# Eight groups of four heads behind an opening of four heads, with the weight unpacking split in two

## The chip, the cores and the metric

The kernel runs on one NeuronCore of one Trainium2 chip. The metric is device time in microseconds from one launch to its end, as a median of several runs; one further execution is profiled. The engines are TensorE (PE; its weight loads are shown as PEld), VectorE (DVE), ScalarE (ACT), GpSimd (POOL) and SyncE (SP), which here issues most DMAs. Each runs its own instructions in program order, and they wait for each other on semaphores.

## What is computed

```python
def reference(x, ctx_2048, g_xattn, g_ffn, ssm_kernel, D, gate_up_packed, gate_up_scales, down_packed, down_scales):
    # x, ctx: (16, 256, 512); 32 heads of 8 channels
    # attention: per head the outer product of ctx with itself over its 8 channels, convolved along
    # the 512 positions with the head's taps (plus D times itself), contracted with layernorm(x)
    x = x + tanh(g_xattn[0]) * attention(ctx, ctx, layernorm(x), ssm_kernel, D)
    # feed-forward: weights are 4-bit floats with one fp16 scale for 128 inputs
    h = silu(gate) * up          # gate, up = layernorm(x) @ w_gu, 512 -> 2 * 1408
    y = h @ w_down               # 1408 -> 512
    return x + tanh(g_ffn[0]) * y / sqrt(mean(y * y) + 1e-6)
```

## The kernel before

A head is 8 channels of all 16 batches: 128 rows of 512 positions. For each head the kernel makes statistics of x and ctx (`stats`, VectorE), scales and turns ctx and x to columns (`turn_c`, `turn_q` on TensorE, `take_c`, `take_q` on ScalarE; from head 8 on they come as columns by DMA instead and POOL scales them), multiplies channel pairs (`pairs`, POOL), splits them into two fp16 parts (`pairs_high` ScalarE, `pairs_low` POOL), and convolves them with a Toeplitz matrix of the taps in four blocks of positions n = 0 to 3 (`conv`, 6 (n + 1) matmuls of 288 columns). VectorE multiplies a block's result by the query columns (`weigh`, three operations into z). The products of a block are then added up in one of two ways: `gather` (18 TensorE matmuls by the identity into y_sum, then a copy by ScalarE, `take_sums`), or `sum` (one VectorE reduction, `sum_terms`). `turn_out` turns the sums back, `add_attention` adds them to x with new moments, and `normalise`, `turn_x`, `x_high` and `x_low` make the two fp16 parts of the feed-forward input.

The feed-forward net works on groups of heads. `gate_up_step` multiplies a tile of 128 outputs by one of four input parts, two matmuls each; ScalarE rescales the bank after each part (`rescale`), and `silu`, `make_h`, `h_high` and `h_low` make h. A group has 22 tiles. `down` multiplies h by the down weights, 33 matmuls of 512 columns a head; `square_y`, `y_scalars` and `finish` make the output row block.

The order of work is written out by ticks. Each tile has 4 ticks and a group 88; `place` puts each stage of each head at a tick, and every engine walks the ticks and takes its own stages in that order. A head's window is 22 ticks; its `add_attention` and what follows stand in the next head's window. A group's downs run in the 88 ticks of the next group, and the heads that a group needs are worked on in the group ahead of it.

Ahead of the ticks stands the opening, written out by hand for each engine. Before the change it holds heads 0 and 1, both by `gather`, with convolutions alternating between two pairs of PSUM banks (of which gate_up later needs one), and VectorE unpacks all six batches of gate weights there. The first two groups have two heads each (256 columns to a matmul), the other seven four heads (512 columns): nine groups. Heads 2 and 3 have wide windows in group 0, in which VectorE also unpacks the three batches of down weights (`unpack` and `down_weights`, lines 1049 to 1131); heads 4 to 7 run in group 1. SP has store_scales and spread_scales, which bring the scales of the down weights to all partitions, at ticks 0 and 8.

## Time and profile before

| | us |
|---|---|
| median of 3 runs | 958.16 (957.37 to 958.84) |
| the profiled execution, its own time | 957.33 |
| its span, first to last instruction | 955.5 |
| TensorE busy in the span | 856.6 (90%) |
| VectorE, ScalarE, GpSimd busy | 628.8, 605.1, 641.2 |
| mean granted TensorE clock | 0.978 of full |

First gate_up matmul of each group, in us from the start of the span: 72.3, 153.5, 242.4, 339.8, 442.0, 544.2, 646.3, 748.5 and 846.0. The rows further down are read as follows: a stage is a stretch of the span (from:to, then its length) with the busy time of each engine, the granted clock of TensorE as a share of full, the share in which the DMA engines were busy and what they moved in GB/s; a timeline row gives an instruction's start and duration, and in square brackets how long its engine had been idle and on whom it waited; a row of groups collects alike instructions. Durations of matmuls overlap, so the start of the next one tells what one takes.

### The profile page before, as it was taken

What the parts mean: (1) busy time and instruction counts of PE and PEld (TensorE: products, weight loads), DVE (VectorE), ACT (ScalarE), POOL (GpSimd) and SP (SyncE); (2) the same over time, 40 slices, a digit from 0 to 9 for tenths busy, and PEclk for the clock granted to TensorE, in tenths of its full rate; (3) what the DMA queues carried; (4) which work ended last, traced back from release to release, by engine and by line L of the source; (5) the groups of instructions that cost most, each with busy time, mean ns of one, the idle gap of its engine ahead of it and who ended that gap; (6) DMA issues with size and microseconds to landing.
All of it is one profiled execution on the core that took longest, in us unless ns stands there. A gap on an engine that the chain in (4) does not pass through costs nothing.

```text
span 955.5 us, 14357 instructions
## 1 busy us (share of the span) xinstructions
PE 856.6 (90%) x5026; PEld 494.9 (52%) x5026; DVE 628.8 (66%) x1265; ACT 605.1 (63%) x1044; POOL 641.2 (67%) x656
## 2 busy tenths in 40 slices
PE   2966757799899899999999999999999999999997
PEld 1854435566455455555555555555555555543343
DVE  6787887787776777767677777777767766521110
ACT  3235666666766766777667676666677666677740
POOL 6544435568888888888888788878887897122221
PEclk9987898999999999999999999999999999999999
DMA  5103101144443434443333343433344320000001
GB/s 168 50 25 90 34 12 34 34 80 91 90 80 89 89 80 90 90 91 90 70 79 84 63 77 91 88 88 87 90 90 89 90 69 12 12 12 12 22 13 43
DMA packets 80119, 64.16 MB, mean 67 GB/s; under 512 B 51312, under 2 KB 61168, under 8 KB 79920
## 3 DMA queue, kind: packets, MB, share of 16 engines
q1 hardware_dynamic: 79040, 61.06, 28.1%
q10 hardware_dynamic: 1008, 2.20, 0.7%
q8 instruction: 40, 0.66, 0.4%
q14 instruction: 31, 0.25, 0.1%
HBM read 54.71 MB, written 8.53 MB: 66 GB/s over the span
## 4 chain that ended last, share of the span: by engine, by line
PE 66%; DVE 13%; ACT 9%; issue 5%; POOL 5%; DMA 1%; ACTq 0%; POOLq 0%; DVEq 0%
PE conv L544 17%; PE gate_up L565 12%; PE gate_up L567 11%; PE y_sum L594 6%; PE y_sum L595 6%; PE y_sum L593 6%; ACT gate_up L724 3%; ACT pair_hi L692 3%; DVE o_cols L1005 2%; POOL pair L829 2%; DVE z L986 2%; PE turn_a L490 2%; DVE z L989 2%; PE turn_b L490 1%; PE gate_up L544 1%
## 5 line engine op out<-in xcount | busy, mean ns | idle before, releaser
L724 ACT ACTIVATE gate_up<-gate_up,step_scale 128x512 f32<-128x512 f32 (+1 forms) x594 | 356.1, 615 | 197.7 <-PE gate_up L567 193.9
L565 PE MATMUL gate_up<-xn_cols,w_gu 128*128 128x512 f16 (+1 forms) x792 | 283.2, 360 | 36.2 <-ACT gate_up L724 17.8
L567 PE MATMUL gate_up<-xn_cols,w_gu 128*128 128x512 f16 (+1 forms) x792 | 282.2, 359 | 0.0
L544 PE MATMUL conv<-pair_hi,t_in 128*128 128x288 f16 x1232 | 255.8, 290 | 20.5 <-DVE z L994 16.4
L1005 DVE TENSOR_REDUCE o_cols<-z 128x128 f32<-128x1280 f32 x120 | 178.3, 1486 | 3.0
L544 PEld LDWEIGHTS conv<-pair_hi,t_in 128*128 128x128 f16 x1232 | 120.6, 99 | 98.8 <-DVE z L994 23.3
L1038 DVE SCALAR_TENSOR_TENSOR silu_g<-gate_up,step_scale,silu_g 128x512 f32<-128x512 f32 (+1 forms) x99 | 68.2, 688 | 136.9 <-PE gate_up L567 135.0
L829 POOL TENSOR_TENSOR pair<-c_cols 128x1024 f32<-128x1024 f32 x64 | 144.2, 2253 | 20.6 <-ACT c_cols L676 17.1
L855 POOL TENSOR_TENSOR pair_lo<-pair,pair_hi 128x1152 f16<-128x1152 f32 x64 | 151.9, 2387 | 0.9 <-ACT pair_hi L692 0.7
L565 PEld LDWEIGHTS gate_up<-xn_cols,w_gu 128*128 128x128 f16 x792 | 78.0, 98 | 125.4 <-ACT gate_up L724 52.5
L986 DVE TENSOR_TENSOR z<-conv,q_cols 128x512 f32<-128x512 f32 x124 | 85.3, 688 | 81.1 <-PE conv L544 80.4
L544 PE MATMUL conv<-pair_lo,t_in 128*128 128x288 f16 x616 | 128.2, 290 | 0.0
L887 POOL TENSOR_TENSOR h_even<-silu_g,h_even 128x512 f16<-128x512 f32 (+1 forms) x55 | 58.4, 1061 | 88.1 <-ACT h_even L732 87.8
L567 PEld LDWEIGHTS gate_up<-xn_cols,w_gu 128*128 128x128 f16 x792 | 78.4, 99 | 48.0
L714 ACT ACTIVATE silu_g<-gate_up,step_scale 128x512 f32<-128x512 f32 (+1 forms) x99 | 63.6, 643 | 43.9 <-PE gate_up L567 40.4
L692 ACT ACTIVATE pair_hi<-pair 128x1152 f16<-128x1152 f32 x64 | 74.3, 1162 | 7.4 <-POOL pair L831 7.3
L544 PEld LDWEIGHTS conv<-pair_lo,t_in 128*128 128x128 f16 x616 | 61.2, 99 | 16.3
L887 POOL TENSOR_TENSOR h_odd<-silu_g,packed_gu 128x512 f16<-128x512 f32 x33 | 38.3, 1159 | 44.8 <-ACT packed_gu L732 44.5
L989 DVE TENSOR_TENSOR z<-conv,q_cols 128x384 f32<-128x384 f32 x124 | 68.1, 549 | 0.0
L593 PE MATMUL y_sum<-w_dn,h_even 128*128 128x512 f16 x165 | 62.5, 379 | 0.0
L594 PE MATMUL y_sum<-w_dn,h_even 128*128 128x512 f16 x165 | 62.5, 379 | 0.0
L595 PE MATMUL y_sum<-w_dn,h_even 128*128 128x512 f16 x165 | 62.5, 379 | 0.0
(148 smaller groups left out, 1180.7 us busy)
## 6 DMA issues: line engine op xcount, KB each, us to landing
c_cols<-ctx_columns SPq DMA_DIRECT2D x24, 384.0 KB, 4.9
q_cols<-x_columns SPq DMA_DIRECT2D x24, 384.0 KB, 6.0
c_in<-ctx SPq DMA_DIRECT2D x64, 128.0 KB
t_in<-toeplitz_taps SPq DMA_DIRECT2D x32, 256.0 KB, 6.1
out<-x SPq DMA_DIRECT2D x64, 128.0 KB
x_in<-x SPq DMA_DIRECT2D x62, 128.0 KB
col_factors<-factor_rows SPq DMA_DIRECT2D x12, 192.0 KB, 5.0
more_factors<-factor_rows SPq DMA_DIRECT2D x12, 192.0 KB, 5.1
```

What stands on the lines that cost most here:

```text
L544: mm = pe.matmul(conv_home(head, n)[:, half, 0:PAIRS], w, m[:, head % 2, 2 * b + half, :], start=(b == 0 and part == 0 and m is pair_hi), ...
L565: pe.matmul(bank, w, xn_cols[:, g % 2, 0, k, columns(g)], start=(k == 0), stop=False, skip_group_check=(k > 0))
L567: mm = pe.matmul(bank, w, xn_cols[:, g % 2, 1, k, columns(g)], start=False, stop=True, skip_group_check=(k > 0))
L593: pe.matmul(bank, h_at(g, 0, c, rows), w_dn[:, 0, c, :], start=(c == 0), stop=False)
L594: pe.matmul(bank, h_at(g, 0, c, rows), w_dn[:, 1, c, :], start=False, stop=False)
L595: mm = pe.matmul(bank, h_at(g, 1, c, rows), w_dn[:, 0, c, :], start=False, stop=(c == IC - 1))
L692: act.activation(pair_hi[:, head % 2, 4 * n:4 * n + 4, :], pair32[:, 4 * n:4 * n + 4, :], ACT.Copy).then_inc(pairs_hi, 1)
L724: act.activation(bank, bank, ACT.Copy, scale=step_scale[:, k, up * IC + u:up * IC + u + 1]).then_inc(step_scaled, 1)
L829: pool.tensor_tensor(pair32[:, g, 0:4 * HALF].rearrange("p g (d c) -> p g d c", d=4), spread(first, 0, 4), spread(first, 8, 4), ALU.mult). ...
L855: pool.tensor_tensor(pair_lo[:, head % 2, g, :], pair32[:, g, :], pair_hi[:, head % 2, g, :], ALU.subtract).then_inc(pairs_lo, 1)
L986: dve.tensor_tensor(spread(first[:, :, 0:HALF], 2 * (HALF + 8), 4), spread(y, HALF, 4), spread(ql, 0, 4), ALU.mult).then_inc(z_filled, 1)
L1005: dve.tensor_reduce(o_cols[:, head % 2, n, :].rearrange("p (g c) -> p g c", g=2), z[:, n % 2].rearrange("p g (s c) w -> p g c s w", s=SLOT ...
```

## The change

All groups have four heads, so there are eight. The opening holds four heads (`OPEN`), all by `gather` and all on the two alternating banks, and its order is skewed: the first convolution of a head stands ahead of the last gather of the head before, and `turn_out`, `turn_x` and `normalise` of a head stand in the middle of the next. The ticks begin at -10 with head 4. Unpacking is cut into two steps, `..._bits` (masks and shifts) and `..._values` (the final shift and the scaling), which stand between the weighings of the opening. Gate batches 4 and 5 and down batch 2 come behind the opening, at ticks 24, 44 and 8. The scratch of the gate batches lies in two slots of x1, that of the down batches with the packed words in the second half of h_even. The down weights count on their own semaphore (`dn_scaled`). SP issues the loads of heads 3 to 6 and the storing and spreading of the down scales in the opening. The diff, cut to its core:

```diff
--- before
+++ after
-SIZES = [2, 2] + [QUAD] * ((HEADS - QUAD) // QUAD)
-GROUPS = len(SIZES)
-FIRST_HEAD = [sum(SIZES[:g]) for g in range(GROUPS + 1)]
-GROUP_OF = [g for g in range(GROUPS) for _ in range(SIZES[g])]
+GROUPS = HEADS // QUAD
 X1_SLOTS = 9
 
-EARLY = 2
+
+OPEN = QUAD
+EARLY = OPEN
...
-WINDOWS = [None, None, 0, 34] + [GROUP_TICKS * (2 + n // QUAD) - 10 - (QUAD - n % QUAD) * HEAD_TICKS
-                                 for n in range(HEADS - QUAD)]
-WINDOWS.append(WINDOWS[-1] + HEAD_TICKS)
+WINDOWS = [GROUP_TICKS * (n // QUAD) - 10 - (QUAD - n % QUAD) * HEAD_TICKS for n in range(HEADS + 1)]
...
-for _n in range(2, HEADS + 1):
-    _wide = WINDOWS[_n + 1] - WINDOWS[_n] if _n < HEADS else HEAD_TICKS
+for _n in range(OPEN, HEADS + 1):
     _stages = (WINDOW + (TURNING if _n + 1 < TURNED else LOADING)
                + (LOADING_AHEAD if _n + 2 >= TURNED else []))
     for _at, _stage, _shift, *_rest in sorted(_stages, key=lambda stage: stage[0]):
         _own = _n + _shift
-        if _own < EARLY and _stage == "sum":
-            _stage = "gather"
-        if _own < HEADS and (_shift >= 0 or _n > 2):
-            place(WINDOWS[_n] + _at * _wide // HEAD_TICKS, _stage, _own, *_rest)
+        if _own < HEADS and (_stage, _own, _rest) != ("conv", OPEN, [0, 0]):
+            place(WINDOWS[_n] + _at, _stage, _own, *_rest)
...
-DOWN_AT = {40: 0, 56: 1, 72: 2}
+DOWN_AT = {8: 2}
+GATE_AT = {24: 4, 44: 5}
 for _tick, _batch in DOWN_AT.items():
-    place(_tick, "unpack_down", _batch)
-place(0, "store_scales")
-place(8, "spread_scales")
+    place(_tick, "down_bits", _batch)
+    place(_tick + 3, "down_values", _batch)
+for _tick, _batch in GATE_AT.items():
+    place(_tick, "gate_bits", _batch)
+    place(_tick + 2, "gate_values", _batch)
...
+        gate_size, gate_sign = x1[:, X1_SLOTS - 2, :].bitcast(I32), x1[:, X1_SLOTS - 1, :].bitcast(I32)
+        spare = even_words[:, 2 * GW - DW - 6 * DN - 2 * DN:2 * GW]
+        packed_dn = spare[:, 0:DW]
+        sizes = [spare[:, DW + n * DN:DW + (n + 1) * DN] for n in (0, 1)]
+        signs = [spare[:, DW + n * DN:DW + (n + 1) * DN] for n in (2, 3)]
+        unpacked = spare[:, DW + 4 * DN:DW + 8 * DN]
...
-            return conv_banks[n % 2 if head < 2 else 0]
+            return conv_banks[n % 2 if head < OPEN else 0]
...
+            store_scales()
+            load_taps(3)
+            load_c(5)
+            load_x(sp, 5)
+            spread_scales()
+            load_taps(4)
+            load_c(6)
+            load_x(sp, 6)
+            for tick in range(FIRST_TICK, LAST_TICK):
...
-                    wait(pe, z_filled, (head * LB + n - (head < 2)) * 3)
+                    wait(pe, z_filled, (head * LB + n - (head < OPEN)) * 3)
...
+            for head in range(OPEN):
+                conv(head, 0, 0)
+                if head > 0:
+                    gather(head - 1, 3)
+                if head == 1:
+                    pe.wait_ge(peaks_wide, 2)
+                    pe.transpose(turn_b[:, P:P + 32], peaks_row[:, 0:P], ident[0:32, 0:32]).then_inc(peaks_turned, 1)
+                for b in range(2):
+                    conv(head, 1, b)
+                turn_c(head + 1)
+                gather(head, 0)
+                if head > 0:
+                    turn_out(head - 1)
+                for b in range(3):
+                    conv(head, 2, b)
+                gather(head, 1)
+                if head == 1:
+                    pe.wait_ge(w_small, 3)
+                turn_q(head + 1)
+                for b in range(LB):
+                    conv(head, 3, b)
+                if head == 0:
+                    pe.wait_ge(q_cols_ready, 4)
+                    pe.wait_ge(w_small, 2)
+                    pe.transpose(turn_b[0:32, 0:P], peaks_at[:, :], ident[:, :]).then_inc(peaks_turned, 1)
+                else:
+                    turn_x(head - 1)
+                gather(head, 2)
+            conv(OPEN, 0, 0)
+            gather(OPEN - 1, 3)
+            turn_out(OPEN - 1)
...
+            for head in range(OPEN):
+                if head > 0:
+                    scale_rows(head + 1)
+                    take_sums(head - 1, 3)
+                make_q(head + 1)
+                take_c(head + 1)
+                take_sums(head, 0)
+                if head > 0:
+                    normalise(head - 1)
+                take_sums(head, 1)
+                take_q(head + 1)
+                pairs_high(head + 1, 0)
+                if head > 0:
+                    x_high(head - 1)
+                pairs_high(head + 1, 1)
+                take_sums(head, 2)
+            take_sums(OPEN - 1, 3)
...
+            for head in range(2, OPEN + 1):
+                pairs(head, 0)
+                pairs(head, 1)
+                norm_scalars(head - 2)
+                pairs_low(head, 0)
+                q_scalars(head + 1)
+                attention_factor(head + 1)
+                pairs_low(head, 1)
...
-            gate_weights(1)
+            gate_bits(1)
+            gate_values(1)
             weigh(1, 0)
-            add_attention(0)
 
             peaks, powers, recips = (const[:, n:n + 2] for n in (PEAK_W, POW_W, REC_W))
             dve.wait_ge(peaks_turned, 2)
             dve.tensor_scalar(peaks, turn_b[:, P:P + 2], 2.0 ** -24, None, ALU.max).then_inc(w_small, 1)
-            weigh(1, 1)
+            stats(3)
             dve.wait_ge(w_small, 3)
             dve.tensor_scalar(powers.bitcast(I32), peaks.bitcast(I32), 0x7F800000, None,
                               ALU.bitwise_and).then_inc(w_small, 1)
+            weigh(1, 1)
             dve.wait_ge(w_small, 4)
             dve.reciprocal(recips, powers).then_inc(w_small, 1)
-            gate_weights(2)
-            weigh(1, 2)
+            add_attention(0)
             dve.wait_ge(w_small, 5)
             dve.tensor_scalar(col(NORM_D), col(REC_D), 2.0 ** 14, None, ALU.mult).then_inc(w_small, 1)
             dve.tensor_scalar(col(H_S), col(REC_W), col(REC_W), 2.0 ** -18, ALU.mult, ALU.mult).then_inc(w_small, 1)
             dve.tensor_scalar(col(INV), col(REC_W), col(REC_W), col(REC_D), ALU.mult, ALU.mult).then_inc(w_small, 1)
-            x_low(0)
-            weigh(1, 3)
+            weigh(1, 2)
             dve.wait_ge(w_small, 8)
             dve.tensor_scalar(col(INV2), col(INV), 2.0 ** -10, None, ALU.mult).then_inc(w_small, 1)
             dve.tensor_scalar(step_scale[:, LB - 1, IC:GU], gate_s[:, LB - 1, IC:GU], col(H_S), None,
                               ALU.mult).then_inc(step_ready, 1)
-            gate_weights(3)
-            add_attention(1)
             dve.wait_ge(w_small, 9)
             dve.tensor_scalar(col(EPS3), col(INV2), col(INV2), RMS_EPS, ALU.mult, ALU.mult).then_inc(w_small, 1)
-            gate_weights(4)
+            split_scales()
+            weigh(1, 3)
+            x_low(0)
+            gate_bits(2)
+            dve.wait_ge(w_small, 10)
+
+            weigh(2, 0)
+            gate_values(2)
+            weigh(2, 1)
+            add_attention(1)
+            stats(4)
+            weigh(2, 2)
+            gate_bits(3)
+            weigh(2, 3)
             x_low(1)
-            stats(3)
-            gate_weights(5)
-            split_scales()
-            dve.wait_ge(w_small, 10)
-            for tick in range(LAST_TICK):
+            gate_values(3)
+
+            weigh(3, 0)
+            down_bits(0)
+            weigh(3, 1)
+            add_attention(2)
+            stats(5)
+            weigh(3, 2)
+            down_values(0)
+            weigh(3, 3)
+            x_low(2)
+            down_bits(1)
+            down_values(1)
...
```

Here `down_bits` and `down_values`, `gate_bits` and `gate_values` are the old instructions in two functions each: four masks or shifts and two ORs, then four shifts and the products with the scales for a down batch; a shift, two masks and an OR, then two shifts and a scaling for a gate batch.

## Rows read from the trace of the kernel before

**Rows 1.** Stages: length, then busy (count) of PE, PEld, DVE, ACT, POOL; PEclk.

```profile
20.20:39.60 19.40, 19.03 (x138) 16.20 (x139) 14.36 (x36) 4.62 (x8) 14.36 (x12) 1.00 0.33 113
39.60:60.30 20.70, 18.36 (x151) 15.82 (x148) 17.86 (x42) 6.35 (x14) 8.78 (x11) 1.00 0.14 39
60.30:72.30 12.00, 3.15 (x14) 2.02 (x14) 11.63 (x22) 2.77 (x4) 4.38 (x4) 0.63 0.00 0
72.30:153.40 81.10, 54.83 (x362) 36.54 (x362) 65.23 (x153) 48.57 (x110) 34.49 (x43) 0.84 0.18 44
153.40:242.40 89.00, 74.33 (x535) 51.34 (x534) 68.48 (x144) 58.70 (x126) 64.27 (x68) 0.98 0.30 61
242.40:339.80 97.40, 87.46 (x514) 49.39 (x514) 71.73 (x143) 67.77 (x109) 82.66 (x81) 1.00 0.41 86
339.80:442.00 102.20, 100.38 (x580) 56.70 (x580) 71.93 (x143) 70.51 (x113) 85.08 (x85) 1.00 0.39 82
```

**Rows 2.** Timeline of TensorE, opening: start, duration, line, operation, count.

```profile
44.71 2.21 PE L521 MATMUL y_sum<-z,ident 128*128 128x128 f32 x18
...
46.75 0.41 PE L544 MATMUL conv<-pair_hi,t_in 128*128 128x288 f16 x2
47.00 0.41 PE L544 MATMUL conv<-pair_lo,t_in 128*128 128x288 f16 x2
...
72.35 0.39 PE L565 MATMUL gate_up<-xn_cols,w_gu 128*128 128x256 f16 x1 [1.63 <-DVE xn_cols L1029]
```

**Rows 3.** Timeline of TensorE in a stage with four heads of everything.

```profile
460.36 0.60 PE L490 MATMUL turn_b<-ident,xn_rows 128*128 128x128 f32 x4
460.80 0.38 PE L593 MATMUL y_sum<-w_dn,packed_gu 128*128 128x512 f16 x1
461.01 0.38 PE L594 MATMUL y_sum<-w_dn,packed_gu 128*128 128x512 f16 x1
```

**Rows 4.** Groups by line and shape: count, busy us, mean ns, idle before.

```profile
L1005 DVE TENSOR_REDUCE o_cols<-z 128x128 f32<-128x1280 f32 x120 | 178.3, 1486 | 3.0
...
L1038 DVE SCALAR_TENSOR_TENSOR silu_g<-gate_up,step_scale,silu_g 128x512 f32<-128x512 f32 x77 | 57.6, 748 | 120.1 <-PE gate_up L567 118.3 <-issue 1.8
...
L1038 DVE SCALAR_TENSOR_TENSOR silu_g<-gate_up,step_scale,silu_g 128x256 f32<-128x256 f32 x22 | 10.6, 480 | 16.8 <-PE gate_up L567 16.7
```

**Rows 5.** Timeline of VectorE, opening and first half group.

```profile
38.75 0.42 DVE L1089 TENSOR_SCALAR packed_gu<-packed_gu 64x512 int32<-64x512 int32 x1
...
42.14 0.68 DVE L986 TENSOR_TENSOR z<-conv,q_cols 128x512 f32<-128x512 f32 x1
...
43.40 0.74 DVE L1014 SCALAR_TENSOR_TENSOR x<-turn_a,head_small,x_in 128x512 f32<-128x512 f32 x1
...
45.32 0.15 DVE L1212 TENSOR_SCALAR const<-turn_b 128x2 f32<-128x2 f32 x1
...
71.61 0.68 DVE L1029 TENSOR_TENSOR xn_cols<-turn_b,xn_cols 128x512 f16<-128x512 f32 x1
...
74.30 0.29 DVE L1089 TENSOR_SCALAR packed_gu<-packed_gu 64x256 int32<-64x256 int32 x1
...
107.32 0.28 DVE L1061 TENSOR_SCALAR h_even<-h_even 128x256 int32<-128x256 int32 x1
...
112.00 0.48 DVE L1038 SCALAR_TENSOR_TENSOR silu_g<-gate_up,step_scale,silu_g 128x256 f32<-128x256 f32 x1
```

**Rows 6.** Timeline of GpSimd and VectorE around 59 us.

```profile
58.67 2.56 POOL L855 TENSOR_TENSOR pair_lo<-pair,pair_hi 128x1152 f16<-128x1152 f32 x1
...
59.03 2.49 DVE L1091 TENSOR_SCALAR h_even<-packed_gu 128x512 int32<-128x512 int32 x1
```

**Rows 7.** Timeline of TensorE, second half group: two turns of finished heads.

```profile
162.67 0.63 PE L490 MATMUL turn_a<-ident,o_cols 128*128 128x128 f32 x4 [1.70 <-DVE o_cols L1005]
...
205.92 0.63 PE L490 MATMUL turn_a<-ident,o_cols 128*128 128x128 f32 x4 [0.31 <-DVE o_cols L1005]
```

**Rows 8.** DMA issues by line: count, KB each, median us from issue to landing.

```profile
h_odd<-dn_rows SPq DMA_DIRECT2D x1, 256.0 KB, 7.1
```

More of the change, by code:

```diff
@@ L631, in _ @@
-            for b in range(LB):
-                conv(1, 3, b)
-            turn_q(2)
-            gather(1, 2)
-            gather(1, 3)
-            turn_out(1)
-            turn_x(1)
-            for tick in range(LAST_TICK):
+            for head in range(OPEN):
[26 more added lines that the diff above has]
+                gather(head, 2)
@@ L639, in _ @@
+            conv(OPEN, 0, 0)
+            gather(OPEN - 1, 3)
+            turn_out(OPEN - 1)
+            for tick in range(FIRST_TICK, LAST_TICK):
                 step = STEPS.get(tick)
@@ L1036, in make_h @@
                 dve.wait_ge(silu_done, pair + 1)
-                rows = silu_g[:, pair % 2, columns(g)]
+                rows = silu_g[:, pair % 2, :]
                 dve.scalar_tensor_tensor(rows, tile_bank(g, 2 * u + 1), step_scale[:, LB - 1, IC + u:IC + u + 1], rows,
@@ L1068, in unpack, with down_values @@
                 bits[0] += 6
[L1069 removed]
+            def down_values(batch):
+                t0, count = DOWN_BATCHES[batch]
+                n = TB * L // 4
+                words = unpacked[:, 0:4 * n].rearrange("p (t k e j) -> p t k e j", t=TB, k=2, e=2)
                 for odd in range(2):
```

215 lines of the change are left out of this document (71 added, 144 removed).

## Prediction

> **What bounds the kernel now.** I read first the busy time of each engine stage by stage, because the share over the whole span (TensorE 90%) averages stages with different limits. The cuts are where TensorE's first gate_up matmul of a group starts. [rows 1] is that view: TensorE is busy for 100.38 of 102.2 us in the first stage with four heads of everything (339.8 to 442.0), and the 513.5 us after it (the span is 955.5) repeat that stage until the convolutions run out. Ahead of 339.8 us it isn't full: 87.46 of 97.4, 74.33 of 89.0, 54.83 of 81.1 and 3.15 of 12.0. So the end is set by TensorE's own work from 339.8 us on, and by chains through VectorE ahead of it.
>
> What TensorE needs at the full level follows from the starts of neighbouring matmuls, not from their durations, which overlap. In [rows 2] two 288-column convolution matmuls take 0.25 us, a gather of 18 matmuls takes 2.04 us (44.71 to 46.75); in [rows 3] a turn of four transposes takes 0.44 us and a 512-column matmul 0.21 us. A head's convolution is 60 matmuls: 7.5 us. A steady group needs 176 x 0.215 = 37.8 (gate_up), 4 x 7.5 = 30.0, 132 x 0.215 = 28.4 (down) and 8 turns, 3.5: 99.7 of its 102.2 us. That is the check that TensorE bounds it.
>
> **Same columns, one stage fewer.** The two half groups run 2 x 176 gate_up matmuls of 256 columns, the new first group 176 of 512: the columns are the same. Nothing after the second full group changes: the last 955.5 - 339.8 = 615.7 us move forward as they are, with the same convolutions, downs and tail. What changes is the 339.8 us ahead of them, in which TensorE needs 12 x 7.5 (convolutions) + 8 x 2.04 (gathers) + 2 x 37.8 (gate_up) + 28.4 (downs) + 40 x 0.44 (turns) = 228 us, and now 244 us, because heads 2 and 3 are summed by eight gathers (8 x 2.04 = 16.3 us) instead of eight VectorE reductions (mean 1486 ns each [rows 4]). The gain has to come out of the other 112 us, in which TensorE there stands still or runs slowly. The sum goes stage by stage.
>
> **First head.** It ends at 39.6 us [rows 1]; only the turn of the second head's context moves behind its first convolutions. ScalarE, which takes it, is busy for 4.62 of those 19.4 us. I add 0.9: 40.5 us.
>
> **Heads 1 to 3 of the opening.** TensorE needs per head 7.5 + 4 x 2.04 + 4 x 0.44 = 17.4 us. VectorE needs [rows 5] 4 x 1.26 (weigh, 42.14 to 43.40), 1.92 (attention added and its moments, 43.40 to 45.32), 2.69 (x_low and stats, 71.61 to 74.30): 9.6 us; with two gate batches at 3.39 (38.75 to 42.14) 16.4 us. One batch op can stand behind a POOL op: the bit op of 59.03 took 2.49 us, where the seven ops of the batch from 38.75 to 42.14 took 0.48 us each in the mean, and it ended soon after the POOL op of 58.67 (2.56 us) [rows 6]. A block is priced at 2.0 us; with one or two VectorE needs 18.4 to 20.4. The nearest measured head is the second one of before, with two gate batches too: 20.7 us, TensorE busy for 18.36 and VectorE for 17.86. I take 20.0, 20.5 and 20.5: 61 us, to 101.5. Bounds: 3 x 17.4 = 52 (TensorE never waits) and 3 x 24 = 72 (VectorE with four blocks in each head). The new order asks for conv(h+1, 0) ahead of the last gather, so POOL's pairs of the next head must be in time: 2 x (pair and pair_lo) is some 10 us in a head of 20, behind the attention moments of the head before; it fits with about 2 us to spare, and costs nothing unless a head falls under 18 us.
>
> **The gap before the first gate_up.** Before it is 12.0 us [rows 1], of which TensorE waits for VectorE's queue (the gate_up of 72.35 waited on xn_cols [rows 2]). Now VectorE has, between its last weigh of head 3 and x_low(3): x_low 0.6, a down batch 4.7 (107.32 to 112.00 [rows 5]) with one block of 2.0, attention 1.9, two weighs 2.5, stats 2.1, two reductions 2.9, x_low 0.6: 17.4 us, of which some 1.4 run while TensorE ends head 3. I take 16: 117.5 us. Bounds 12 (as before) and 21 (two more blocks).
>
> **First group with four heads.** It has no downs. TensorE needs 37.8 + 30 + 16 turns at 0.44 = 74.8 us; VectorE 68.48 [rows 1] + 11 x (0.748 - 0.480) for wider products (line 1038 by shape [rows 4]) + 3.4 + 2.2 + 4.7 for two gate batches (the second has half the columns; 2.2 is between half of 3.4 and all of it) and a down batch = 81.7. No engine is full, and the pace is that of the chain convolution, weigh, sum, turn: in the stage from 153.4, with half as wide gate_up, the turn of a finished head comes at 162.67 and, two heads later, at 205.92 [rows 7], 21.6 us a head. To that stage's 89.0 I add half of the 4.7 us that TensorE has more, and three quarters of the 10.3 us of unpacking (the down batch stands between a weigh and its sum, the gate batches partly where VectorE waits for the third convolution): 89.0 + 2.4 + 7.7 = 99 us, to 216.5. Bounds 84 (a little over VectorE's need) and 110 (all of it, and three blocks).
>
> **Second full group.** Convolutions, 512-column gate_up, four downs: it is the stage of 102.2 us. TensorE is full there: 318.7 us. Bounds 100 and 104.
>
> **What is moved at no price.** On SP, the loads of heads 3 to 6 and the storing and spreading of the down scales stand in the opening in program order. store_scales waits for VectorE's split of the scales (some 54 us by the steps above), and load_taps(3), load_c(5) and load_x(5) stand behind it; they are needed from 80 us on. The spread is issued behind load_x(5), which waits for attention of head 1, at some 67 us; the last of its five transfers took 7.1 us from issue to landing [rows 8], so with some 4 us for issuing the five it is there by 79 us, and the first product that wants it comes near 93. The cover is 14 us; without it, VectorE stands in down_values and weigh(3,3) behind it, and TensorE with that. The split of unpacking in bits and values, the buffers in x1 and h, and the own semaphore for the down weights cost nothing themselves.
>
> **Sum.** 318.7 + 615.7 = 934.4 us of span; the profiled execution of before has 955.5 of span in 957.33, so 936.2, and the median of the runs is 0.8 above that execution: **937.0 us**, 2.2% under 958.16.
>
> **A rule against it.** [rows 6] show one VectorE op ending with the POOL op beside it. The Trainium skill, SBUF — State Buffer, section Who interferes with whom, says that a VectorE op with two SBUF inputs, or in a two-port mode, and a GpSimd op hold a port pair in turn, and that the later one fully blocks. The row agrees. By that rule each unpacking op can lose what is left of a POOL op, and the opening now unpacks while POOL makes pairs in every head; it would make the time that of rival C.
>
> **Rivals.** B, the idle goes further: the heads run at 18.7 us, the gap stays at 12, the first group takes 91 and the second 101. 40.5 + 56 + 12 + 91 + 101 = 300.5, so 918.8. For it: TensorE's share of 19.03 in 19.4 us in the first head. Against it: the second head and the stage of 89.0, where the chain waits.
>
> C, VectorE becomes the bound through POOL: two blocks in each of the seven batches that come after the first, 14 x 2.0 = 28 us, of which the sum has three, 6. Of the other 22 about a third falls where VectorE waits: +15, so 952. For it: POOL is busy for 64.27 of 89.0 us in the stage with four heads. Against it: the batch of 38.75 met none.
>
> D, slower than before: TensorE's clock falls to 1.2 GHz in the opening. The granted clock is a mean of 0.63 over the gap, where TensorE is busy 3.15 of 12 us, and 0.84 in the stage after it, with 54.83 of 81.1; both levels are mixed there. It is 1.00 in the two heads of the opening, busy for 19.03 of 19.4 and 18.36 of 20.7 us. If the waits of heads 2 and 3 bring it to 1.2 GHz, each takes 2 x 17.4 = 35 us instead of 20.5: +29, so 966. From one and a half such heads on, the gain is gone. The Trainium skill, TensorE: Matmul & The Clock Gate, section HAM oscillation, warns that a TensorE that pauses often swings between the two rates; the rows of the two heads don't show it.
>
> **Chances.** Forecast (928 to 946) 0.61, B 0.18, C 0.14, D 0.07. The range leaves out D, the lower half of B and the upper third of C: 918 to 953. About 0.2% (1.9 us) is what a measurement here can tell from no change; the forecast, B and nearly all of C are faster by more: 0.90; within it 0.03, the upper end of C; slower 0.07, which is D.
>
> **What would show it.** The first gate_up matmul, of 512 columns, starts near 117 us; heads end in the opening about 20 us apart (a turn of o_cols each), with a granted clock of 1.00 until the last; the group's first and second stage take 99 and 102 us; what follows takes 615.7 as before. B shows as turns under 19 us apart, C as many unpacking ops of over 2 us, D as convolution pairs 0.5 us apart inside the opening. I am wrong if the stages after 318.7 us aren't TensorE's alone, or if the first group takes over 115 us.

## The result, and the profile after

The changed kernel takes **937.02 us** (median of 4 runs, 935.94 to 938.59) where the kernel before takes 957.76 us beside it: a ratio of 0.9785, with a 95% interval of 0.9773 to 0.9796. The forecast was 937.0 us, in a range of 918 to 953. The profiled execution of the changed kernel took 938.59 us, the longest of the four, with a span of 936.8; the spans of the other three were 934.1 to 935.9.

The stages of the changed kernel, cut as [rows 1] were: the four heads of the opening (each ends with its last gather), the gap up to the first gate_up matmul at 112.06 us, the first group, the second group, and all that is left. The columns are those of [rows 1].

```profile
20.20:40.10 19.90, 19.57 (x148) 16.70 (x148) 14.02 (x35) 6.11 (x11) 15.41 (x15) 1.00 0.34 115
40.10:61.50 21.40, 19.42 (x151) 17.46 (x152) 19.09 (x52) 7.65 (x14) 12.50 (x15) 0.92 0.14 39
61.50:79.60 18.10, 17.62 (x150) 15.92 (x149) 17.06 (x43) 7.51 (x15) 12.17 (x13) 1.00 0.60 126
79.60:97.80 18.20, 17.35 (x148) 15.64 (x146) 17.23 (x46) 6.89 (x13) 12.89 (x13) 1.00 0.17 51
97.80:112.00 14.20, 7.87 (x43) 5.67 (x43) 13.47 (x28) 3.13 (x6) 4.99 (x8) 0.76 0.07 20
112.00:219.00 107.00, 82.66 (x471) 46.86 (x470) 90.43 (x172) 75.38 (x120) 67.52 (x64) 0.94 0.25 49
219.00:321.20 102.20, 100.38 (x581) 56.79 (x582) 71.93 (x143) 70.52 (x113) 84.99 (x86) 1.00 0.40 82
321.20:936.80 615.60, 596.17 (x3304) 321.39 (x3304) 366.88 (x698) 407.79 (x663) 419.49 (x427) 1.00 0.29 67
```

The last two rows are the forecast to the tenth: 102.2 us, with TensorE busy for 100.38 as in the last of [rows 1], and 615.6 us. So the whole gain of span (955.5 - 936.8 = 18.7 us) lies ahead: the stage that began at 339.8 us in [rows 1], with everything before it, now begins at 321.2 us.

In the opening the rows show TensorE as the limit in heads 2 and 3: busy for 17.62 of 18.1 and 17.35 of 18.2 us. In head 1 the granted clock is 0.92: behind a wait of 1.98 us for VectorE TensorE ran at 1.2 GHz, the lower of its two levels, for some 3.4 us. In the first group no engine is full, and VectorE is the busiest, for 90.43 of 107.0 us. The pace of the finished heads there is that of their turns; the column in brackets is TensorE's wait just before, and what ended it.

```profile
122.78 0.41 PE L482 MATMUL turn_a<-ident,o_cols 128*128 128x128 f32 x2 [2.68 <-DVE o_cols L986]
153.05 0.66 PE L482 MATMUL turn_a<-ident,o_cols 128*128 128x128 f32 x2 [2.19 <-DVE o_cols L986]
181.35 0.41 PE L482 MATMUL turn_a<-ident,o_cols 128*128 128x128 f32 x2 [1.34 <-DVE o_cols L986]
204.22 0.52 PE L482 MATMUL turn_a<-ident,o_cols 128*128 128x128 f32 x3 [1.25 <-DVE o_cols L986]
```

The heads come 30.3, 28.3 and 22.9 us apart, where [rows 7] gave 21.6: the first two hold the unpacking, the third holds none. Each turn waits for VectorE's sum.

The unpacking itself met GpSimd, as the op of [rows 6] did. The timeline of GpSimd in two stretches of the first group (start, duration, engine, line), and that of VectorE beside it:

```profile
141.58 2.37 POOL L836 TENSOR_TENSOR pair_lo<-pair,pair_hi 128x1152 f16<-128x1152 f32 x1
144.43 2.50 POOL L836 TENSOR_TENSOR pair_lo<-pair,pair_hi 128x1152 f16<-128x1152 f32 x1 [0.47 <-ACT pair_hi L679]
...
167.38 2.28 POOL L810 TENSOR_TENSOR pair<-c_cols 128x1024 f32<-128x1024 f32 x1
...
174.18 2.41 POOL L836 TENSOR_TENSOR pair_lo<-pair,pair_hi 128x1152 f16<-128x1152 f32 x1
```

```profile
141.73 2.51 DVE L1090 TENSOR_SCALAR packed_gu<-packed_gu 64x512 int32<-64x512 int32 x1
144.27 0.43 DVE L1092 TENSOR_SCALAR x<-packed_gu 128x512 int32<-128x512 int32 x1
144.62 2.60 DVE L1093 TENSOR_SCALAR x<-packed_gu 128x512 int32<-128x512 int32 x1
...
167.49 2.32 DVE L1093 TENSOR_SCALAR x<-packed_gu 128x256 int32<-128x256 int32 x1
...
173.64 3.10 DVE L1106 TENSOR_SCALAR w_gu<-x 128x256 int32<-128x256 int32 x2
```

The op that begins between two of GpSimd's takes 0.43 us. Those that begin just behind the start of one take 2.32 to 2.60 us, and end 0.15 to 0.3 us after it (141.58 + 2.37 = 143.95; 141.73 + 2.51 = 144.24); the pair at 173.64, of which the first took 0.73 us, ends 0.15 us after the last of GpSimd's. Four of these blocks lie in the first group, some 8.9 us.

The gap, as the chain of waits crosses it (start, duration, engine and line):

```profile
100.35 1.22 DVE w_dn L1075
101.57 0.67 DVE x L995
102.26 0.70 DVE bn L998
...
103.48 0.60 DVE z L967
104.08 0.47 DVE z L970
104.55 0.21 DVE z L975
...
104.80 3.06 PE conv L536 x12
107.86 0.85 PE turn_a L482 x4
108.71 0.85 PE turn_b L482 x4
109.56 2.65 PE conv L536 x18
112.22 0.22 PE gate_up L557
```

TensorE stands still until VectorE is through its queue (down batch 1, attention of head 3, weigh(4, 0)), 5.87 us in all, and then runs its own work slowly: four transposes in 0.85 us, where [rows 3] have 0.44. The granted clock is at the lower of its two levels, 1.2 GHz, from 103.5 to 110.3 us.

### The profile page after: what moved, and what is told of

It reads as the page before. It is cut to its first block, busy times and chain, and to the rows that moved or that the text cites. A ratio compares the mean times of both kernels' runs of the same rounds, so it can differ in the third digit from the quotient of the medians.

```text
span 936.8 us, 14160 instructions
## 1 busy us (share of the span) xinstructions
PE 863.2 (92%) x4994; PEld 497.9 (53%) x4994; DVE 623.1 (67%) x1246; ACT 592.4 (63%) x964; POOL 641.6 (68%) x645
## 4 chain that ended last, share of the span: by engine, by line
PE 74%; DVE 11%; ACT 8%; issue 4%; POOL 2%; DMA 1%; SPq 0%; ACTq 0%; POOLq 0%; DVEq 0%
PE conv L536 19%; PE gate_up L557 13%; PE gate_up L559 12%; PE y_sum L587 7%; PE y_sum L586 7%; PE y_sum L585 7%; ACT gate_up L711 3%; ACT pair_hi L679 2%; PE y_sum L513 2%; PE turn_a L482 2%; DVE o_cols L986 2%; DVE z L967 2%; PE turn_b L482 1%; PE gate_up L536 1%; DVE z L970 1%
## 5 line engine op out<-in xcount | busy, mean ns | idle before, releaser
L711 ACT ACTIVATE gate_up<-gate_up,step_scale 128x512 f32<-128x512 f32 x528 | 342.6, 662 | 179.2 <-PE gate_up L559 176.5
L557 PE MATMUL gate_up<-xn_cols,w_gu 128*128 128x512 f16 x704 | 269.4, 383 | 17.5 <-ACT gate_up L711 13.6
L559 PE MATMUL gate_up<-xn_cols,w_gu 128*128 128x512 f16 x704 | 268.5, 381 | 0.0
L536 PE MATMUL conv<-pair_hi,t_in 128*128 128x288 f16 x1184 | 243.9, 290 | 24.5 <-DVE z L975 16.7
L986 DVE TENSOR_REDUCE o_cols<-z 128x128 f32<-128x1280 f32 x112 | 166.3, 1485 | 3.1 <-issue 0.3
L810 POOL TENSOR_TENSOR pair<-c_cols 128x1024 f32<-128x1024 f32 x64 | 144.7, 2260 | 18.2 <-ACT c_cols L663 15.1
L1019 DVE SCALAR_TENSOR_TENSOR silu_g<-gate_up,step_scale,silu_g 128x512 f32<-128x512 f32 x88 | 65.8, 747 | 122.8 <-PE gate_up L559 122.8
L557 PEld LDWEIGHTS gate_up<-xn_cols,w_gu 128*128 128x128 f16 x704 | 69.1, 98 | 99.2 <-ACT gate_up L711 41.0
L559 PEld LDWEIGHTS gate_up<-xn_cols,w_gu 128*128 128x128 f16 x704 | 69.3, 98 | 49.1 <-issue 1.3
L868 POOL TENSOR_TENSOR h_odd<-silu_g,packed_gu 128x512 f16<-128x512 f32 x44 | 51.0, 1159 | 63.7 <-ACT packed_gu L719 63.3
L868 POOL TENSOR_TENSOR h_even<-silu_g,h_even 128x512 f16<-128x512 f32 x44 | 51.0, 1159 | 60.0 <-ACT h_even L719 59.5
L701 ACT ACTIVATE silu_g<-gate_up,step_scale 128x512 f32<-128x512 f32 x88 | 60.7, 690 | 46.9 <-PE gate_up L559 43.4
L585 PE MATMUL y_sum<-w_dn,h_even 128*128 128x512 f16 x176 | 66.7, 379 | 0.0
L586 PE MATMUL y_sum<-w_dn,h_even 128*128 128x512 f16 x176 | 66.7, 379 | 0.0
L587 PE MATMUL y_sum<-w_dn,h_even 128*128 128x512 f16 x176 | 66.7, 379 | 0.0
```

The lines of the kernel that those rows point to most:

```text
L536: mm = pe.matmul(conv_home(head, n)[:, half, 0:PAIRS], w, m[:, head % 2, 2 * b + half, :], start=(b == 0 and part == 0 and m is pair_hi), ...
L557: pe.matmul(bank, w, xn_cols[:, g % 2, 0, k, :], start=(k == 0), stop=False, skip_group_check=(k > 0))
L559: mm = pe.matmul(bank, w, xn_cols[:, g % 2, 1, k, :], start=False, stop=True, skip_group_check=(k > 0))
L585: pe.matmul(bank, h_at(g, 0, c, rows), w_dn[:, 0, c, :], start=(c == 0), stop=False)
L586: pe.matmul(bank, h_at(g, 0, c, rows), w_dn[:, 1, c, :], start=False, stop=False)
L587: mm = pe.matmul(bank, h_at(g, 1, c, rows), w_dn[:, 0, c, :], start=False, stop=(c == IC - 1))
```

## The experiments

Times are medians; ratios are against the kernel before, run beside each; the stages are those of the profiled execution.

**No unpacking in the first group.** Gate batches 4 and 5 and down batch 2 are left out, and their weights are zeros.

```diff
-DOWN_AT = {8: 2}
-GATE_AT = {24: 4, 44: 5}
+DOWN_AT = {}
+GATE_AT = {}
...
+            pool.memset(flat_gu, 0).then_inc(z_zeroed, 1)
+            pool.memset(flat_dn[:, :, 2048:2816], 0).then_inc(z_zeroed, 1)
```

> Left out: gate batches 4 and 5 and down batch 2 (their weights are zeros), nothing else moves. In the changed kernel the first group takes 106.9 us, and VectorE spends 20.4 us of it on these three batches, 8.9 of them behind POOL's pair_lo. Theory (the chain through VectorE sets the pace, and unpacking stands on it nearly whole): the stage falls to 88 to 92 us, the total to 919 to 923. Rival (the wide gate_up and the stretches at 1.2 GHz set the pace, unpacking is mostly hidden): the stage stays over 100, the total over 930.

926.29 us, 0.9669 (0.9654 to 0.9683). Its first group, same view as above:

```profile
111.50:206.30 94.80, 77.37 (x471) 44.33 (x469) 70.38 (x142) 74.78 (x120) 66.84 (x64) 1.00 0.27 56
```

VectorE loses 90.4 - 70.4 = 20 us of work and the stage 12.1; the granted clock is 1.00 in all of it, so the stretches at 1.2 GHz are gone with the unpacking, and what they cost is part of the 12.1. The result lies between the two theories: unpacking is most of what the stage has too much, but without it the stage still takes 94.8, not 88 to 92.

**No unpacking in heads 2 and 3.** Gate batches 2 and 3 and down batches 0 and 1 are left out of the opening.

```diff
-            gate_bits(2)
...
-            gate_values(2)
...
-            gate_bits(3)
...
-            gate_values(3)
...
-            down_bits(0)
...
-            down_values(0)
...
-            down_bits(1)
-            down_values(1)
```

> Left out: gate batches 2 and 3 and down batches 0 and 1, which the opening unpacks in heads 2 and 3 and in the gap (their weights are zeros). Theory (TensorE bounds heads 2 and 3, VectorE only the gap): the two heads stay within 1 us of 36.4 together, the gap falls from 14.2 to 7 to 9, the total to 930 to 932. Rival (VectorE bounds the heads too): they lose 2 us or more together, and the total comes to 927 to 929.

934.01 us, 0.9748 (0.9733 to 0.9763). Head 2, then the gap:

```profile
61.10:78.70 17.60, 17.46 (x151) 15.87 (x149) 9.75 (x28) 7.48 (x14) 11.15 (x12) 1.00 0.62 134
...
96.30:108.20 11.90, 8.05 (x43) 5.83 (x44) 9.83 (x24) 3.13 (x6) 4.63 (x9) 0.71 0.08 25
```

In head 2 VectorE falls from 17.06 to 9.75 us and the head from 18.1 to 17.6: the unpacking there lies beside TensorE's work, and 17.4 us, what the forecast had for TensorE alone, is the floor; the two heads take 35.2 us together instead of 36.3, just outside the 1 us that the theory allowed. The gap shrinks by 2.3 us and not to the 7 to 9 expected, because a second limit appears under the first. In the trace of this run VectorE waits 4.69 us for the turn of head 3, whose attention and weigh(4, 0) come next, and from TensorE's first convolution behind them (100.78) to the first gate_up (108.18) it is 7.4 us, as in the changed kernel (7.3).

**VectorE sums heads 2 and 3 instead of the gathers.** The old way of summing for these two heads alone.

```diff
-                gather(head, 0)
+                if head < 2:
+                    gather(head, 0)
...
             weigh(2, 1)
+            sum_terms(2, 1)
```

> Undoes one part: heads 2 and 3 of the opening are summed by eight VectorE reductions (11.2 us) instead of eight gathers on TensorE (16.3 us). Theory (VectorE is nearly full in these heads, busy for 17.1 and 17.4 of 18.2 us): each head takes 22 to 23 us, the total 944 to 948. Rival (TensorE bounds them and VectorE has room): the heads fall to 15 to 16 us, the total to 931 to 934.

951.85 us, 0.993 (0.991 to 0.995). These heads have no gathers, so the rows are cut from the turn of head 1 to that of head 2, and on to that of head 3:

```profile
63.30:84.10 20.80, 12.40 (x76) 8.62 (x76) 20.22 (x40) 6.49 (x10) 12.95 (x12) 0.77 0.51 115
84.10:107.30 23.20, 11.99 (x60) 7.78 (x61) 22.62 (x41) 4.79 (x7) 13.83 (x12) 0.72 0.11 34
```

VectorE is now full (20.22 of 20.8, 22.62 of 23.2), and the two stretches take 44.0 us, where the same turns of the changed kernel lie 32.3 us apart (66.00 to 98.30). The first gate_up starts at 122.56 us, 10.5 later, and the first group takes 110.3. The total lies above even the theory's 944 to 948. The sums that TensorE took over (16.3 us of gathers) cost 14.8 us of time when VectorE takes them back: most of the gain of 20.7 (957.76 - 937.02) hangs on them.

**The gather ahead of the next convolution.** Undoes the swap in the skewed order.

```diff
             for head in range(OPEN):
-                conv(head, 0, 0)
                 if head > 0:
                     gather(head - 1, 3)
+                conv(head, 0, 0)
```

> Undoes one part of the skew: the last gather of a head stands ahead of the first convolution of the next instead of behind it. Theory (that gather waits for the head's last weigh, and the convolution of 0.75 us fills the wait): 0.7 us more at each of three or four heads, the total 939 to 940. Rival (POOL's pairs or VectorE set the pace at that point): within 0.7 us of the changed kernel.

936.58 us, 0.9783 (0.9764 to 0.9803): no difference. The heads take 19.8 (at a clock of 1.00), 18.0 and 17.9 us, the gap 15.0, the first group 106.9. The rival holds: that swap gives nothing and costs nothing.

**Gate batches at other ticks of the first group.** The same instructions, placed where GpSimd makes no pairs.

```diff
-GATE_AT = {24: 4, 44: 5}
+GATE_AT = {31: 4, 53: 5}
```

> Gate batches 4 and 5 move in the first group from ticks 24 and 44 (POOL makes pairs) to ticks 31 and 53 (behind a head's last weigh, where POOL is idle for 4 to 9 us in the changed kernel). Theory (the blocks behind POOL's pair_lo, 6.7 us in these two batches, are the dear part of the 12.2 us that the unpacking costs the stage): the first group falls from 106.9 to 100 to 104 us, the total to 930 to 935. Rival (the place doesn't matter, since earlier they lay partly where VectorE waits anyway): the stage stays at 105 to 108.

934.87 us, 0.9766 (0.9752 to 0.9781). The first group, and two of its groups on VectorE (busy us, mean ns, idle before):

```profile
111.30:215.30 104.00, 81.11 (x471) 45.62 (x469) 80.75 (x172) 75.04 (x120) 67.12 (x64) 0.97 0.25 51
```

```profile
L1090 DVE TENSOR_SCALAR packed_gu<-packed_gu 64x512 int32<-64x512 int32 x1 | 0.4, 424 | 0.0
L1093 DVE TENSOR_SCALAR x<-packed_gu 128x512 int32<-128x512 int32 x1 | 0.4, 420 | 0.0
```

The same two ops took 2.51 and 2.60 us in the changed kernel. With the blocks gone VectorE has 9.7 us less (90.43 to 80.75), and the stage 2.9 us less (106.9 to 104.0), the upper end of the theory. The batches moved as well, so the 2.9 us are blocks and places together; and the interval of the total still touches that of the changed kernel. The rest of the 9.7 us turned into waiting: VectorE's idle time ahead of weigh's first product grew from 11.1 to 13.6 us and that ahead of the gate_up products from 1.7 to 7.4, as the next two fences show (changed kernel, then this one; the last field is the idle time before the group, and what ended it).

```profile
L967 DVE TENSOR_TENSOR z<-conv,q_cols 128x512 f32<-128x512 f32 x17 | 11.7, 686 | 11.1 <-PE conv L536 11.0
...
L1019 DVE SCALAR_TENSOR_TENSOR silu_g<-gate_up,step_scale,silu_g 128x512 f32<-128x512 f32 x10 | 7.4, 743 | 1.7 <-PE gate_up L559 1.7
```

```profile
L967 DVE TENSOR_TENSOR z<-conv,q_cols 128x512 f32<-128x512 f32 x17 | 11.7, 686 | 13.6 <-PE conv L536 13.5
...
L1019 DVE SCALAR_TENSOR_TENSOR silu_g<-gate_up,step_scale,silu_g 128x512 f32<-128x512 f32 x10 | 7.5, 745 | 7.4 <-PE gate_up L559 7.4
```

**Filler matmuls in the gap.** Twenty-four matmuls whose results nothing reads keep TensorE at work while it waits.

```diff
             turn_out(OPEN - 1)
+            pe.wait_ge(w_scaled, 1)
+            for _ in range(24):
+                pe.matmul(y_sum[:, :], w_gu[:, 0, 0:P], w_gu[:, 1, 0:L], start=True, stop=True)
```

> Adds 24 matmuls of 512 columns (5.2 us) into an unused bank, behind the last turn of the opening, where TensorE waits 5.9 us for VectorE; their result is not read. Theory (the 1.2 GHz stretch from 103.5 to 110.3 us comes from that wait and lengthens the convolutions and turns behind it): the stretch goes, the gap falls from 14.2 to 11 to 12.5 us, the total to 933 to 935.5. Rival (VectorE sets the gap whatever the clock): the gap stays within 0.7 us of 14.2, the total at 937.

939.97 us, 0.9819 (0.9801 to 0.9837): slower than the changed kernel. The stretch at 1.2 GHz moved from 103.5 to 110.4 us, and the first convolution after the wait took 1.5 us instead of 3.06; but the gap is 14.9 us:

```profile
97.70:112.60 14.90, 11.61 (x67) 7.01 (x67) 13.46 (x28) 3.11 (x6) 7.53 (x10) 0.93 0.13 36
```

VectorE did not take weigh(4, 1) up any sooner: between 104.54 and 107.94 us it had stats and a sum in its queue. TensorE waited 2.14 us for it, and the stretch at 1.2 GHz came behind that wait and took in the first gate_up. The theory that the low clock makes the gap long falls. The gap is what the rival had, at its edge; the total is not, since the first group behind it took 108.6 us instead of 106.9.

**Filler matmuls in the first group too.** Ten more ahead of each turn of heads 4 to 6.

```diff
+                        if OPEN <= what[0] < OPEN + 3:
+                            fill(10)
                         turn_out(*what)
```

> As the run with matmuls in the gap, with ten more (2.2 us) ahead of each of three turns in the first group, where TensorE waits about 3 us. Theory (the three stretches at 1.2 GHz in that group, 13.6 us together, cost it 2 to 4 us): the stretches go, the first group falls from 106.9 to 103 to 105 us, the total to 930 to 933. Rival (the added matmuls delay gate_up and the chain as much as the clock gives back): the stage stays at 106 or more.

939.8 us, 0.9818 (0.9803 to 0.9832). The gap took 13.9 us, all of it at a granted clock of 1.00, and the first group 108.4:

```profile
110.80:219.20 108.40, 87.39 (x500) 49.24 (x498) 91.14 (x172) 75.32 (x120) 66.14 (x62) 0.95 0.24 47
```

By its times the rival holds. But the clock of the stage is 0.95, where it was 0.94: of some 13.7 us at 1.2 GHz 10.2 are left, at other places, so the run raised the clock in the gap and hardly in the group. What the low clock costs the first group stays open.

**Gate batches earlier.** Batches 1 to 4 each one place up in the opening, so that the first group has batch 5 alone.

```diff
-GATE_AT = {24: 4, 44: 5}
+GATE_AT = {44: 5}
...
+            gate_bits(1)
+            gate_values(1)
             weigh(0, 3)
```

> Each of the gate batches 1 to 3 is unpacked one place earlier in the opening (batch 1 in head 0, where VectorE waits 3 to 4 us), so that batch 4 takes the place of batch 3 and leaves the first group. Theory (batch 4 costs the first group 5 to 6 us, and the opening is bounded by TensorE in heads 0 and 1): the first group falls to 100 to 102 us, the opening grows by 0 to 1.5 us, the total falls to 931 to 934. Rival (VectorE bounds the opening as well): the opening grows by 3 us or more, the total stays at 935 to 938.

934.77 us, 0.9778 (0.9754 to 0.9802). The opening's heads end at 40.1, 59.8, 77.8 and 96.1 us, no later than before; the first group takes 103.7 us (100 to 102 expected), the gap 14.4. The first two heads:

```profile
20.20:40.10 19.90, 19.24 (x148) 16.33 (x146) 17.83 (x43) 6.10 (x11) 15.76 (x15) 1.00 0.34 109
40.10:59.80 19.70, 17.82 (x151) 16.10 (x152) 16.96 (x52) 7.75 (x14) 12.41 (x14) 1.00 0.14 42
```

It is the first head that takes one more batch for nothing (VectorE busy for 17.83 us instead of 14.02, both in 19.9); heads 1 to 3 unpack as much as before. Head 1 takes 19.7 us instead of 21.4, this time at full clock. The gain of 3.2 us is one of the stage: the interval of the total overlaps that of the changed kernel.

**Earlier, and the last one later.** The one above with batch 5 at tick 53, as in the run with both batches later.

```diff
-GATE_AT = {44: 5}
+GATE_AT = {53: 5}
```

> The two last edits together: gate batches 1 to 4 one place earlier, and gate batch 5 at tick 53. Theory (each batch in the first group costs it what VectorE spends on it, less what it waits there anyway: down batch 2 some 3 us, gate batch 5 some 2 at tick 53): the first group takes 99 to 102 us, the opening as in the run with earlier batches, the total 931 to 933.5. Rival (the two gains are the same one): the total stays at 934 to 935.

**934.13 us, 0.9742 (0.9724 to 0.976)**: the shortest time of a version that unpacks everything. Its interval lies below that of the changed kernel (0.9773 to 0.9796), but touches those of the two edits by themselves. The first group:

```profile
113.20:214.50 101.30, 80.79 (x470) 45.35 (x467) 77.43 (x165) 74.83 (x120) 66.84 (x64) 0.97 0.26 52
```

The stage takes 5.6 us less than in the changed kernel and lies where the theory had it; the total lies in the 934 to 935 of the rival, so that the two gains add up is shown for the stage and not for the whole. The stage starts at 113.2 us, where the run before, with the same opening, started it at 110.5. The first head ended 1.3 us later, and head 1 ran in part at 1.2 GHz:

```profile
41.40:62.70 21.30, 19.41 (x151) 17.50 (x152) 17.14 (x52) 7.75 (x14) 12.36 (x14) 0.92 0.15 39
```

VectorE has as much to do there as in the run before (17.14 and 16.96 us), and the head takes 21.3 us instead of 19.7. Two executions of one opening can differ by this much.

**All gate batches in the opening.** Batch 5 goes into head 1 as well.

```diff
-GATE_AT = {53: 5}
+GATE_AT = {}
...
             split_scales()
+            gate_bits(5)
+            gate_values(5)
             weigh(1, 3)
```

> As the run with earlier batches, with gate batch 5 in head 1 ahead of its last weigh, where VectorE waits 2.2 us, so that the first group unpacks down batch 2 alone. Theory: the first group takes 97 to 99 us (94.8 without any unpacking), head 1 grows by no more than 1 us, the total falls to 928 to 931. Rival (VectorE is as full in the opening as in the first group): head 1 grows by 2 us or more, the total stays over 932.

935.42 us, 0.976 (0.9746 to 0.9775). The first group takes 100.3 us and head 1, where the batch stands, 21.6 (21.3 in the run before), but head 2 now takes 20.7 instead of 18.0, and VectorE is busy for 20.29 of it:

```profile
62.00:82.70 20.70, 18.03 (x150) 15.79 (x149) 20.29 (x42) 7.49 (x14) 12.78 (x12) 1.00 0.52 115
```

The total is the rival's, but not for its reason: at a like clock (0.92 in both) head 1 grows by no more than the theory allowed, and head 2 has the same instructions as in the run before. What is new is that its ops meet GpSimd's. Two of VectorE's groups in head 2, first in the run before, then in this one:

```profile
64.84 0.75 DVE L1106 TENSOR_SCALAR w_gu<-x 128x512 int32<-128x512 int32 x2
...
73.99 0.42 DVE L1093 TENSOR_SCALAR x<-packed_gu 128x512 int32<-128x512 int32 x1
```

```profile
64.75 2.82 DVE L1106 TENSOR_SCALAR w_gu<-x 128x512 int32<-128x512 int32 x2
...
75.69 2.60 DVE L1093 TENSOR_SCALAR x<-packed_gu 128x512 int32<-128x512 int32 x1
```

In this run both end 0.3 us after an op of GpSimd's that lay beside them (65.00 + 2.28 and 75.50 + 2.51). The added batch moved the rest of the queue against GpSimd's pairs; whether the batch fits in the opening at another place was not tried.

**The next head's moments after x_low.** On top of the one above, 2.0 us (stats) are taken out of VectorE's queue in the gap.

```diff
+    if _n == OPEN:
+        _stages = [({"stats": 10, "scalars": 11}.get(stage[1], stage[0]),) + tuple(stage[1:]) for stage in _stages]
```

> As the run with all gate batches in the opening, and the statistics of head 6 (2.0 us on VectorE) stand behind x_low(3) instead of ahead of it. Theory (VectorE's queue sets the gap, so what is taken out of it ahead of x_low(3) shortens it): the gap falls by 1.3 to 2.2 us, the total by 1 to 2. Rival (the turns and the normalising of head 3 set the gap): it stays within 0.5 us.

934.98 us, 0.9756 (0.974 to 0.9773): nothing gained, the gap is 14.3 us, where the run before had 13.8. TensorE's convolution now comes last, and VectorE waits for it:

```profile
109.12 0.69 DVE L969 TENSOR_TENSOR z<-conv,q_cols 128x512 f32<-128x512 f32 x1 [1.63 <-PE conv L538]
```

That convolution ran at the low clock (105.95 to 109.02). Together with the filler matmuls this says that from weigh(4, 0) on two chains of nearly the same length set the gap: VectorE's queue, and TensorE at 1.2 GHz behind its wait. Shortening one of them alone gives nothing; both at once was not tried. Ahead of weigh(4, 0) there is one chain, and there the run without unpacking in heads 2 and 3 did gain 2.3 us.

**Half the gate_up matmuls of the first group.** On top of the version without unpacking there, the matmuls with the low part of the activations of group 0 are left out: 88 x 0.215 = 18.9 us of TensorE's work.

```diff
-                pe.matmul(bank, w, xn_cols[:, g % 2, 0, k, :], start=(k == 0), stop=False,
-                          skip_group_check=(k > 0))
-                mm = pe.matmul(bank, w, xn_cols[:, g % 2, 1, k, :], start=False, stop=True,
-                               skip_group_check=(k > 0))
+                mm = pe.matmul(bank, w, xn_cols[:, g % 2, 0, k, :], start=(k == 0), stop=(g == 0),
+                               skip_group_check=(k > 0))
+                if g > 0:
+                    mm = pe.matmul(bank, w, xn_cols[:, g % 2, 1, k, :], start=False, stop=True,
+                                   skip_group_check=(k > 0))
```

> Left out: the unpacking in the first group, as in the first run (its first group takes 94.8 us), and there also the second, low part of every gate_up matmul pair of that group, 88 matmuls or 18.9 us of TensorE; all other engines do the same work. Theory (TensorE's gate_up lies about half on the chain that sets the pace, the share that the forecast took): the stage falls by 7 to 12 us, to 83 to 88. Rival (the chain through VectorE and ScalarE alone sets the pace): it falls by under 4 us, to 91 or more. Other rival (TensorE's queue is the pace): it falls by 16 us or more.

925.22 us, 0.9636 (0.9612 to 0.966). The first group:

```profile
111.70:204.20 92.50, 65.80 (x383) 37.98 (x380) 69.15 (x139) 72.76 (x118) 65.24 (x64) 0.94 0.29 56
```

18.9 us less for TensorE make the stage 2.3 us shorter, and the heads come 25.06, 22.43 and 22.78 us apart, against 24.9, 22.86 and 22.86. The rival's number holds: gate_up mostly fills TensorE's waits, and the pace comes from elsewhere. Two things are not shown. With less to do TensorE fell to 1.2 GHz for some 10.2 us of this stage (0.94), where the run without unpacking has 1.00 throughout; by these rows that can have hidden at most half of it, 5.1 us, which with the 2.3 is still less than half of 18.9. And that the pace is VectorE's and ScalarE's is what is left over: GpSimd's pairs and the convolutions are on the chain too, and no run took work from any of them alone.

## Why the prediction was right

The total was right to the tenth, but that is luck: of its terms two were too long and one was too short, and they cancel. The mechanism was right in the second group and what follows, in the pace of the first group (the chain through the heads) and in what bounds the gap, and wrong in heads 2 and 3.

- **First head**: 40.5 forecast, 40.1 measured. Right.
- **Heads 1 to 3**: 61 us forecast, 57.7 measured (21.4, 18.1, 18.2). In the first of them the forecast was 1.4 short: VectorE is busy for 19.09 us, with a 2.89 us bit op and a 2.22 us one on the constants among it, and TensorE ran there for some 3.4 us at 1.2 GHz. The clock has a part in it: the same opening at full clock (the run with matmuls in the first group too) took 20.8 us for this head, and in the two runs with earlier batches it makes the difference between 19.7 and 21.3. Heads 2 and 3 were 2.4 and 2.3 us too long. The step that was mis-sized is VectorE's need of 18.4 to 20.4 us as the bound. It needs 17.06 and 17.23, the blocks that fall there included, which is under TensorE's 17.4; and the experiment without unpacking shows what TensorE's side alone gives, 17.6. The nearest row, the second head of before, had the constants in it and was not such a head.
- **The gap**: 16 forecast, 14.2 measured. The queue was rightly named (the chain above goes through the down batch, attention and the weighs), but the forecast had one limit where, behind weigh(4, 0), there are two. Up to here the changed kernel is 117.5 - 112.06 = 5.4 us ahead of the sum.
- **First group**: 99 forecast, 106.9 measured, the largest miss, and it goes the other way. Two of its terms were wrong. Unpacking was put at three quarters of 10.3 us, 7.7; it takes 20.4 us of VectorE and 12.1 us of time (first experiment). Most of VectorE's difference is blocks: the sum had none of them here, only in its upper bound, and there are four. Of the 4.4 us of time they are, with the places, 2.9 by the experiment with other ticks. The other term is the 2.4 us for "half of TensorE's extra": halving gate_up gives 2.3 us for 18.9, so half was too much, and this term was too long and not too short. Without unpacking the stage takes 94.8 us and not 91.4; what makes it 5.8 us longer than the 89.0 of [rows 1] stays open. ScalarE is busy for 74.78 us in it, against 58.70 in the stage of 89.0, but no run took work from it alone.
- **Second group and the rest**: 102.2 and 615.7 forecast, 102.2 and 615.6 measured.
- **Sum**: -0.4 for the first head, -3.3 for heads 1 to 3, -1.8 for the gap, +7.9 for the first group. These make 2.4 us of span more than the 934.4 of the sum, which is what the profiled execution has (936.8); the forecast put the median 0.8 us above the profiled execution, and it lies 1.6 us below, which takes just these 2.4 us back. That too is luck.
- **What was moved at no price**: hidden, as forecast. The last transfer of the spread was issued at 71.5 us and took 8.8, so it is there at 80.3; the first product that wants it starts at 90.15. The cover is 9.9 us, not 14. The swap of gather and convolution costs nothing (fourth experiment), but it gives nothing either, also in heads of 18 us.

**The rivals.** B had two of its four parts right (heads under 19 us, a shorter gap) but needed the first group at 91 us. C's mechanism is there, and in the changed kernel it costs the first group more than heads 2 and 3, which TensorE bounds; with one batch more (all gate batches in the opening) it lengthens head 2 as well. The Trainium skill, SBUF — State Buffer, section Who interferes with whom, says that a VectorE op in a two-port mode and a GpSimd op that share a port pair take it in turn and that the later one fully blocks; the fences above agree, each of the four ops ending 0.15 to 0.3 us after the GpSimd op beside it. What decides the price is what comes next: with both gate batches placed clear of GpSimd's pairs VectorE had 9.7 us less to do and the stage took 2.9 us less, so four blocks at 2.0 us would have been too dear by nearly a factor of three, as far as a run that moves the batches too can tell. The other 9.2 us of the 12.1 stay in that run: they are the unpacking without blocks (104.0 - 94.8). D did not come as priced: the granted clock is 1.00 in heads 2 and 3. Its mechanism shows for some 3.4 us of head 1 (0.92), where the forecast had expected 1.00. Where VectorE sums those heads, TensorE is busy for 12.40 of 20.8 us and the clock falls to 0.77 and 0.72. There the Trainium skill's warning in TensorE: Matmul & The Clock Gate, section HAM oscillation, that a TensorE which pauses often swings between its rates, agrees with the rows; the gathers are what keeps heads 2 and 3 clear of it. How much of that run's 14.8 us is the clock and how much VectorE can't be told from it.

**Where the gain came from**, then: of the 20.7 us, 14.8 go with the eight gathers in heads 2 and 3. That the rest comes from the stage less that four heads of opening and groups of four allow is the account that fits, but no run took it by itself. The change had 2.9 us more in it, in the places of the gate batches alone.

## What to carry to other kernels

A sum over stages is only as good as the limit named in each: ask of every stage which engine would still hold it if the named one were free, since two chains of nearly the same length side by side (the gap) give nothing to whoever shortens one. Move side work into the stages where its engine has slack, and look at what it pushes against: one gate batch more in the first head took 3.2 us off the first group at no price in the opening, a second one in head 1 took 1.0 us more and made head 2 longer by 2.7 us, because ops that had been clear of GpSimd's now met them. Before a stage of one profiled execution is explained, look for a second execution of the same code: here one opening came out 2.7 us apart. And when a sum comes out right, check it term by term: here -5.4 and +7.9 us met.

## What was not expected of the hardware

- Full clock where TensorE waits anyway bought next to nothing: the gap with fillers ran at 1.00 instead of 0.76 and took 13.9 us instead of 14.2 (13.8 in a run without fillers, at 0.75).
- A block does not scale with the op that is blocked: a 64x512 op of 0.42 us and a 128x256 op of 0.29 us took 2.51 and 2.32 us, the time of the GpSimd op they started beside (2.37 and 2.28).
- Both of GpSimd's long ops do it, pair_lo (2.4 us) and the product pair (2.28 us); an op that started between two of them took 0.43 us.
